# A graph network on one core: standardization in the two node layers moved between ScalarE and VectorE, the transposed x read in place, two weight matrices multiplied into one

**Trace summary.** The page is one execution under the profiler, slowest core; times in us unless marked ns, Lnnn a source line. Parts: engine busy times, 40 slices in busy tenths (PEclk is TensorE's granted clock), DMA queues, the critical chain, the costliest instruction groups (busy, mean ns, idle before and its releaser), DMA issues. The chain is left out here.

```text
span 3303.4 us, 64113 instructions
## 1 busy us (share of the span) xinstructions
PE 2432.7 (74%) x15525; PEld 2062.9 (62%) x15526; DVE 2072.9 (63%) x4709; ACT 832.0 (25%) x1142; POOL 2196.8 (67%) x2202
## 2 busy tenths in 40 slices
PE   6999999998999965666666666666666666666655
PEld 4777777776877755555555565555555665556653
DVE  9999999985333364555555555555555555555557
ACT  5555555541000021121212121211221121212121
POOL 0757556405777627777777777777777777777755
PEclk9999999998999977777777777777777777777777
DMA  6544444417887613333333333333333333333321
GB/s 160 176 170 171 156 172 161 158 59 244 283 286 275 240 62 94 94 96 94 95 94 95 94 95 94 95 95 95 94 94 95 94 95 94 95 94 96 94 66 30
DMA packets 215428, 416.57 MB, mean 126 GB/s; under 512 B 81203, under 2 KB 167196, under 8 KB 202062
## 3 DMA queue, kind: packets, MB, share of 16 engines
q0 software_dynamic: 103104, 198.02, 23.1%
q1 hardware_dynamic: 107950, 216.27, 18.9%
q10 hardware_dynamic: 4320, 1.65, 0.2%
HBM read 317.63 MB, written 98.11 MB: 126 GB/s over the span
## 5 line engine op out<-in xcount | busy, mean ns | idle before, releaser
L727 POOL DMA_INDIRECT room<-hidden_table,idx x1572 | 1487.0, 946 | 494.0 <-issue 493.1
L1030 PE MATMUL psum<-w_edge_sb,ea_sb 128*128 128x192 f32 x3232 | 920.1, 465 | 479.0 <-DVE room L1807 477.6
L1030 PEld LDWEIGHTS psum<-w_edge_sb,ea_sb 128*128 128x128 f32 x3232 | 850.4, 288 | 503.2 <-DVE room L1807 488.4
L828 PE MATMUL psum<-x,room 128*128 128x291 bf16 (+1 forms) x5488 | 765.7, 288 | 10.4 <-DVE x L1581 6.0
L687 POOL DMA_INDIRECT room<-x_table,row_index x480 | 535.1, 1115 | 328.6 <-issue 142.8
L1176 ACT ACTIVATE room<-room 128x768 f32<-128x768 f32 x404 | 335.9, 841 | 1397.3 <-DVE room L1807 1152.4
L828 PEld LDWEIGHTS psum<-x,room 128*128 128x128 f16 x5488 | 535.4, 98 | 168.4 <-DVE x L1581 7.3
L1807 DVE TENSOR_TENSOR room<-room,psum 128x768 f32<-128x768 f32 (+1 forms) x404 | 359.3, 931 | 408.1 <-DMA room<-hidden_table,idx 395.0
L1011 PE MATMUL psum<-ol,room 128*97 128x64 f32 x3224 | 336.7, 261 | 259.2 <-DVE ol L1828 259.2
L1011 PEld LDWEIGHTS psum<-ol,room 128*97 128x97 f32 x3224 | 312.6, 175 | 325.5 <-issue 280.2
L1138 ACT CAST room<-psum 128x784 f16<-128x784 f32 x448 | 362.1, 812 | 323.1 <-PE psum L821 322.2
(11 more groups left out here) (208 smaller groups left out, 1242.2 us busy)
## 6 DMA issues: line engine op xcount, KB each, us to landing
counts<-room SPq DMA_DIRECT2D x52, 1568.0 KB, 5.4
room<-counts SPq DMA_DIRECT2D x52, 1568.0 KB
key<-hidden_table SPq DMA_DIRECT2D x3000, 0.8 KB
key<-hidden_table ACTq DMA_DIRECT2D x2120, 0.8 KB
ea_sb<-in_ea SPq DMA_DIRECT2D x202, 128.0 KB, 2.4
room<-hidden_table,idx POOLq DMA_INDIRECT x1572
room<-x_table,row_index POOLq DMA_INDIRECT x480
hidden_table<-room SPq DMA_DIRECT2D x7, 672.0 KB, 3.5
```

Of the source, the lines that this page charges most:

```text
L727: pool.indirect_dma_start(hid[:, k, t, 0:D2], None, hidden_table, bass.IndirectOffsetOnAxis(ap=idx[:, k, t:t + 1].bitcast(U32), axis=0),). ...
L828: mm = nc.tensor.matmul(psum[0:CW, bank, 0:3 * width], slab[:, t * CW:(t + 1) * CW], x3[:, t, :, 0:width], start=(t == 0), stop=(t == NT - 1))
L1030: mm = nc.tensor.matmul(pre_ps[h][:, t, :], ea_sb[:, k, h * P:h * P + P], w_edge_sb[:, t, :], start=True, stop=True)
```

**Starting point.**

| what | before |
|---|---|
| median of 3 runs | 3305.85 us (3305.09 to 3313.89) |
| profiled execution, its own time | 3305.23 us |
| span of its profile | 3303.4 us |
| busy share PE / DVE / ACT / POOL | 74% / 63% / 25% / 67% |
| mean granted TensorE clock | 0.833 of full speed |
| node layer | about 1171 to 1234 us |
| edge pass | about 1234 to 3216 us |
| output layer | about 3216 to 3304 us |

**Computes.**

```python
def _L0(h, src, dst):                       # two rounds of a mean over neighbours
    neigh1 = mean_agg(h)
    neigh2 = mean_agg(neigh1)
    return 0.5 * neigh1 + 0.5 * neigh2

def _L1(x, src, dst, edge_attr, ...):
    edge_input = concatenate([x[src], edge_attr])
    messages = gelu(edge_input @ mW1 + mb1) @ mW2 + mb2
    gates = sigmoid(gelu(edge_input @ gW1 + gb1) @ gW2 + gb2)
    aggregated = segment_sum(messages * gates, dst)
    update = gelu(concatenate([x, aggregated]) @ uW1 + ub1) @ uW2 + ub2
    return layernorm(x + update) * ln_g + ln_b

x = layernorm(x + _L0(x, src, dst))
x = layernorm(x + _L1(x, src, dst, edge_attr, ...))
```

**Modification.** In the node layer VectorE computes mean and variance and, new, the product of minus the mean and 1/sqrt(variance) (`centre`); ScalarE standardizes in place with scale and bias, one instruction for each tile. xT gets a row of ones and feeds the hidden product, so the stage copy and the copy back to x_nm go. The hidden rows have two buffers, and the last chunk goes in two parts. GpSimd's memsets of ones lie between its powers. In the output layer the product of mW2 (with its bias) and the aggregate half of uW1 is formed once, late in the second count pass; the two matrix multiplications by them, with the copy between, become one. The x half of the first chunk's update no longer waits for the end of the edge pass. The update's PSUM and SBUF tiles have two buffers. ScalarE does the first standardization there, VectorE the second, and VectorE also the gain and shift of the last chunk. Unchanged are the two count passes but for the small product, and the edge pass.

The diff, cut to its core (declarations, stores and waits that follow from them are left out):

```diff
...
             pool.wait_ge(count2.done, 1)
+            for c in range(NC):
+                if c:
+                    pool.wait_ge(node2.rstd, c)
+                nc.gpsimd.memset(xT[D:DA, c * CN:(c + 1) * CN], 1.0).then_inc(s_bias_rows, 1)
+                pool.wait_ge(s_bias_rows, c + 1)
+                if c >= 2:
+                    pool.wait_ge(node2.normed, c - 1)
+                power(c % 2, c, node2.var, node2.rstd)
+            pool.wait_ge(node2.rstd, NC)
+            for n, one in enumerate((hid[:, :, :, D2:D2 + 1], updT[0][D:DA, :], updT[1][D:DA, :])):
...
+            for c in range(NC):
+                if c >= 2:
+                    pool.wait_ge(node3.normed, c - 1)
+                power(c % 2, c, node3.var, node3.rstd)
+                if c >= 1:
+                    affine(c - 1)
+                if c >= 2:
+                    outer_power(c - 2)
+            outer_power(NC - 2)
+            outer_power(NC - 1)
...
+                if isinstance(c, int) and c == NCC - 4:
+                    pe.wait_ge(s_weights, 176)
+                    nc.tensor.transpose(psum[0:D, 0, 0:DA], w_msg2_sb[:, :], ident[0:DA, 0:DA]).then_inc(s_both, 1)
+                if isinstance(c, int) and c == NCC - 2:
+                    pe.wait_ge(s_both_kept, 1)
+                    nc.tensor.matmul(psum[0:DA, 1, 0:D], w_msg2T[:, :], w_upd1a_sb[:, :], start=True, stop=True)\
+                        .then_inc(s_both, 1)
             over_chunks(pe, spread_chunk)
             put(count2, last, last % 2, D, 2 * GTURNS + 1)
+            pe.wait_ge(s_both_kept, 2)
...
+            def turn_x(n, c, a, b):
+                pe.wait_ge(node2.normed, n + 1)
                 if c:
                     pe.wait_ge(node2.x_kept, c)
+                for j in range(a, b):
+                    mm = nc.tensor.transpose(turned_x[0:D, j, :], x_nm[:, c * C + j, :], ident[:, :])
                 mm.then_inc(node2.x_turned, 1)
...
+            def hidden_part(n, c, a, b):
+                pe.wait_ge(node2.x_kept, n + 1)
+                pe.wait_ge(s_bias_rows, c + 1)
                 if c:
                     pe.wait_ge(node2.copied, c)
-                for j in range(C):
-                    mm = nc.tensor.matmul(hid_ps[:, j, :], stage_x[:, j, :], w_node_sb[:, :], start=True, stop=True)
+                for j in range(a, b):
+                    at = (c * C + j) * P
+                    mm = nc.tensor.matmul(hid_ps[:, j, :], xT[:, at:at + P], w_node_sb[:, :], start=True, stop=True)
                 mm.then_inc(node2.product, 1)
...
-            def second_message_layer(c):
...
+            def update_ps(c, q):
+                return psum[0:D, (0 if c % 2 else 2) + q, 0:CN // 2]
+            def first_update_layer(c):
+                if c >= 2:
+                    pe.wait_ge(node3.hidden, c - 1)
                 for q in range(2):
                     at = c * CN + q * (CN // 2)
-                    mm = nc.tensor.matmul(psum[0:D, q, 0:CN // 2], w_msg2_sb[:, :], acc[:, at:at + CN // 2],
-                                          start=True, stop=True)
-                mm.then_inc(node3.turned, 1)
-            def first_update_layer(c):
-                if c:
-                    pe.wait_ge(node3.hidden, c)
+                    nc.tensor.matmul(update_ps(c, q), w_upd1x_sb[:, :], xT[0:D, at:at + CN // 2], start=True, stop=False)
+                if c == 0:
+                    pe.wait_ge(pass3.done, 1)
                 for q in range(2):
                     at = c * CN + q * (CN // 2)
-                    nc.tensor.matmul(psum[0:D, 2 + q, 0:CN // 2], w_upd1x_sb[:, :], xT[:, at:at + CN // 2],
-                                     start=True, stop=False)
-                pe.wait_ge(node3.x_staged, c + 1)
-                for q in range(2):
-                    mm = nc.tensor.matmul(psum[0:D, 2 + q, 0:CN // 2], w_upd1a_sb[:, :],
-                                          aggT[:, q * (CN // 2):(q + 1) * (CN // 2)], start=False, stop=True)
-                mm.then_inc(node3.x_turned, 1)
+                    mm = nc.tensor.matmul(update_ps(c, q), w_both[:, :], acc[:, at:at + CN // 2], start=False, stop=True)
+                mm.then_inc(node3.x_added, 1)
...
+            pe.wait_ge(pre_added, 2 * NG)
+            first_update_layer(0)
             for c in range(NC):
-                first_update_layer(c)
                 if c + 1 < NC:
-                    second_message_layer(c + 1)
+                    first_update_layer(c + 1)
                 second_update_layer(c)
...
-            def copy_hidden(c):
-                act.wait_ge(node2.x_turned, c + 1)
-                nc.scalar.copy(stage_x[0:D, :, :], turned_x[0:D, :, :]).then_inc(node2.x_staged, 1)
-                nc.scalar.copy(xT[:, c * CN:(c + 1) * CN],
-                               psum[0:D, 2:4, :].rearrange("p b n -> p (b n)")[:, 0:CN]).then_inc(node2.x_kept, 1)
-                act.wait_ge(node2.product, c + 1)
-                if c:
-                    act.wait_ge(node2.stored, 16 * c)
-                nc.scalar.copy(hid_nm[:, :, :], hid_ps).then_inc(node2.copied, 1)
+            act.wait_ge(s_both, 1)
+            nc.scalar.copy(w_msg2T[:, :], psum[0:D, 0, 0:DA]).then_inc(s_both_kept, 1)
+            act.wait_ge(s_both, 2)
+            nc.scalar.copy(w_both[:, :], psum[0:DA, 1, 0:D]).then_inc(s_both_kept, 1)
+            def norm_x(n, c, a, b):
+                act.wait_ge(node2.scaled, c + 1)
+                for j in range(a, b):
+                    x_tile = x_nm[:, c * C + j, :]
+                    last = nc.scalar.activation(x_tile, x_tile, ACT.Identity, bias=centre[:, c % 2, j:j + 1],
+                                                scale=rstd[:, c % 2, j:j + 1])
+                last.then_inc(node2.normed, 1)
+            def keep_x(n, c, a, b):
+                act.wait_ge(node2.x_turned, n + 1)
+                nc.scalar.copy(xT[0:D, c * CN + a * P:c * CN + b * P],
+                               psum[0:D, 2:4, :].rearrange("p b n -> p (b n)")[:, a * P:b * P]).then_inc(node2.x_kept, 1)
+            def copy_hidden(n, c, a, b):
+                act.wait_ge(node2.product, n + 1)
+                if c >= 2:
+                    act.wait_ge(node2.stored[c % 2], 16 * (c // 2))
+                nc.scalar.copy(hid_rows[c % 2][:, a:b, :], hid_ps[:, a:b, :]).then_inc(node2.copied, 1)
...
-            for c in range(NC):
-                copy_hidden(c)
+            for n, part in enumerate(PARTS):
+                norm_x(n, *part)
+                if n:
+                    copy_hidden(n - 1, *PARTS[n - 1])
+                keep_x(n, *part)
+            copy_hidden(len(PARTS) - 1, *PARTS[-1])
...
+            def inner_norm(c):
+                act.wait_ge(node3.scaled, c + 1)
+                for j in range(C):
+                    last = nc.scalar.activation(out_nm[:, c * C + j, :], updated[c % 2][:, j, :], ACT.Identity,
+                                                bias=centre[:, c % 2, j:j + 1], scale=rstd[:, c % 2, j:j + 1])
+                last.then_inc(node3.normed, 1)
+            update_gelu(0)
+            update_gelu(1)
             for c in range(NC):
-                copy_aggregate(c)
-                update_gelu(c)
+                inner_norm(c)
+                if c + 2 < NC:
...
+            def scales(q, c, known, done):
+                dve.wait_ge(known, c + 1)
+                nc.vector.scalar_tensor_tensor(out=centre[:, q, :], in0=mean_var[:, q, :, 0], scalar=-1.0,
+                                               in1=rstd[:, q, :], op0=ALU.mult, op1=ALU.mult).then_inc(done, 1)
+            def standardize(q, chunk, done):
                 for j in range(C):
-                    last = nc.vector.tensor_scalar(to(j), chunk(j), mean_var[:, q, j, 0:1], rstd[:, q, j:j + 1],
+                    last = nc.vector.tensor_scalar(chunk(j), chunk(j), mean_var[:, q, j, 0:1], rstd[:, q, j:j + 1],
                                                    ALU.subtract, ALU.mult)
                 last.then_inc(done, 1)
...
-            def normed_x(c, before):
-                step, n = steps(dve, node2.step, before)
-                if c:
-                    dve.wait_ge(node2.x_turned, c)
-                standardize(node2, 0, c, at(x_nm, c), lambda j: t2[:, j, :], node2.normed)
-                dve.wait_ge(node2.normed, c + 1)
-                step(nc.vector.tensor_scalar(x_of(c), t2[:, :, :], 0.0, None, ALU.add))
-            K2 = 4
+                moments(c % 2, step, at(x_nm, c), node2.var)
             mix(0, 0)
-            for c in range(NC - 1):
-                first_moments(c, K2 * c + 1)
-                mix(c + 1, K2 * c + 3)
-                normed_x(c, K2 * c + 4)
-            first_moments(NC - 1, K2 * (NC - 1) + 1)
-            normed_x(NC - 1, K2 * (NC - 1) + 3)
-            dve.wait_ge(node2.step, K2 * NC)
+            for c in range(NC):
+                first_moments(c, 3 * c + 1)
+                if c + 1 < NC:
+                    mix(c + 1, 3 * c + 3)
```

(133 more changed lines are left out.)

64 lines of the change are left out of this document (24 added, 40 removed).

**Effect.** Change in run time: -0.29%.

The changed kernel takes 3297.33 us (median of 7 runs, 3293.21 to 3299.34) where the kernel before takes 3305.09 us in the same comparison (median of 7). The ratio is 0.9971, with a 95% interval of 0.9961 to 0.9982: faster by about 8 us, or 0.3%. The profiled execution of the changed kernel took 3299.34 us, the slowest of its seven. The forecast was 3284 us, 3275 to 3293.

The account below looks back on a forecast made before the run. VectorE was taken to bound both node stages, the gathers the untouched edge pass. Savings of 9 us (node layer) and 13 us (output layer), with about half a microsecond's cost, gave 22 us off: 3284 us, 3275 to 3293 in 8 of 10 cases.

Parts of the forecast that it names:

- 9 in the node layer: Node layer: 7 us saved over the chunks and two more from transposes that no longer wait for the memsets.
- 13 in the output layer: Output layer: about 9 us saved on VectorE's work and 4 us at the head.
- Not all of it is saved, because ScalarE becomes the limit: Node layer: ScalarE sets about 5.1 us a chunk, where VectorE took about 6.2; 7 us saved over the chunks.
- VectorE loses its 16 us: Node layer: the standardization (12.4 us) and the copy back (3.6) leave VectorE.
- The 2 us of transposes that no longer wait for the memsets: Node layer: transposes freed of the wait for the memsets save two us besides the 7 over the chunks.
- Seven small activations: Node layer: ScalarE gains seven activations a chunk, estimated at 0.3 us each, and loses the 0.90 us stage copy.
- The half microsecond for the weight product: Count pass: forming the weight product there costs about half a microsecond.
- Behind the first update 9 us: Output layer: VectorE loses 12.3 us, gains about 3; first chunks stall on GpSimd; about 9 us stay saved.
- comes close to the limit: Output layer: GpSimd, busy 43.38 us, comes close to the limit, and the first chunks stall on it.
- The head, 4 us forecast: Output layer's head: a copy (0.90 us) and one product (602 ns a matrix multiplication) go, x half early: 4 us.
- the x half is done early: Output layer's head: the x half of the update is done early, part of the 4 us saved there.
- The other side: Both node stages: TensorE at 1.2 GHz sets the pace, node layer some 11 us more, about 3317 us; slower had 0.02.

**Why the prediction was wrong.**

The change was forecast to save 22 us, 9 in the node layer and 13 in the output layer, for 3284 us (3275 to 3293). It saved 8: 3297.33 us against 3305.09, above the range. The direction was right, the size was not; and whether it is faster by over 0.3%, to which the prediction gave 0.92, is not settled by 0.29%, with 0.18 to 0.39% as the interval.

**What decides the measured outcome.** The output layer became 7.3 us shorter in the profile (87.3 to 80.0 us), as the first standardization left VectorE, whose busy time there fell by as much (62.07 to 54.67 us). No run undid that part alone, so this cause is read from the profiles. The node layer gave nothing (61.9 to 63.6 us), because moving the standardization to ScalarE closed a loop through three engines. VectorE's `centre` releases ScalarE (2.61 us for a chunk's seven instructions). TensorE turns ScalarE's result and, behind it in the queue, the neighbour sums of a later chunk. VectorE mixes those sums and writes the next `centre` behind them. One round took 6.24 us at a granted clock of 1.00 and 7.1 to 7.6 with TensorE at the 1.2 GHz level for a part, where VectorE alone had needed 6.2 to 6.5 before. With one line moved, so that TensorE turns the sums before the x, the later rounds fell to 4.9 us, the node layer to 53.2 us, and the kernel to 3286.14 us, where the kernel before took 3304.7: ratio 0.9946 (0.9932 to 0.9959).

**Which step failed.** The step was "Not all of it is saved, because ScalarE becomes the limit", with a round of 5.1 us and 7 us saved over the chunks. It counted each engine's work in a chunk and left out the order of TensorE's and VectorE's queues. The profiles of three kernels, with the node layer in three parts (us):

| part of the node layer | before | as changed | changed, sums turned first |
|---|---|---|---|
| to the first standardization by VectorE, or the first `centre` | 9.3 | 7.0 | 7.3 |
| the six rounds from there to the last chunk's | 37.7 | 38.5 | 32.5 |
| from there to the first gather | 14.9 | 18.1 | 13.4 |

So the rounds became 0.8 us longer, not 7 shorter; with the order mended they became 5.2 shorter, and ScalarE, busy for 4.58 us of a 4.88 us round, was the limit then. The size of the work was read nearly rightly and the dependence was not. That the mended stage as a whole is 8.7 us shorter than the one before, close to the 9 forecast, is in part luck: behind the last chunk the product into the hidden features took 4.85 us at the 1.2 GHz level before and 2.54 us at the 2.4 GHz level there.

In the kernel before, the sums stood behind the turned x in TensorE's queue in the same way; but x was standardized by VectorE itself, which then had the copy back and the next statistics to do until the sums came. From one of its rounds, in which VectorE mixes (L1695) without a wait:

```profile
1187.45 1.77 DVE L1683 TENSOR_SCALAR t<-x_nm,mean_var,rstd 128x96 f32<-128x96 f32 x7
...
1189.28 0.97 PE L984 MATMUL psum<-ident,t 128*96 128x128 f32 x7 [0.60 <-DVE t L1683]
...
1190.08 0.74 PE L974 MATMUL psum<-ident,acc 96*128 96x96 f32 x7
...
1191.88 0.85 DVE L1695 TENSOR_TENSOR t<-psum,inv_deg 128x672 f32<-128x672 f32 x1
```

**The other terms of the node layer.** That VectorE loses its 16 us was nearly right: its busy time fell by 14 (52.86 to 38.81). The 2 us of transposes that no longer wait for the memsets came: from the end of the count passes to the first mix it took 3.6 us before (1171.70 to 1175.30) and 1.3 after (1170.62 to 1171.90). Seven small activations were estimated at 0.3 us each and took 0.37 (2.61 for seven). By the Trainium skill, "ScalarE: Activation LUTs", section "What ACT_TABLE_LOAD costs", an activation takes 186 ns and 0.833 ns an element, each pointer operand adds about 93 ns, and neighbours overlap by as much; for 96 elements with two pointers that is an estimate of 0.45 us for one and 2.6 us for seven in a row. The trace agrees, with 0.454 us and 2.61. The half microsecond for the weight product does not show: the count passes took 1171.7 us in the profile before and 1170.6 in the one after.

**The output layer, 13 us forecast, 7.3 measured.** Behind the first update 9 us were forecast and 6.8 came (76.8 to 70.0 us). The missing part is a cost that was not counted: VectorE's addition of epsilon to seven variances, 0.17 us alone, took 1.3 to 1.5 us whenever GpSimd was at its gain or shift, and ended with it. With the addition written as a reduction it took 0.17 us each time, beside a gain or shift too. The sign of it was there in the kernel before: six additions took 0.53 us, and once the seven standardizations of a chunk took 4.35 us instead of 1.76:

```profile
3285.76 4.35 DVE L1683 TENSOR_SCALAR room<-room,mean_var,rstd 128x96 f32<-128x96 f32 x7
3285.97 1.60 POOL L743 TENSOR_TENSOR room<-room,ln_gb_sb 128x672 f32<-128x672 f32 x1 [0.25 <-DVE room L1683]
...
3287.72 1.62 POOL L743 TENSOR_TENSOR room<-room,x 128x672 f32<-128x672 f32 x1
```

From these rows an estimate is 4.8 us of such holds before. After, five additions and one product of `centre` make 7.6, so 2.8 us came on top, about what is missing. The Trainium skill says in "GPSIMD Engine Reference", section "8. Key points", that GpSimd shares its SBUF interfaces with VectorE, with "contention with DVE instructions in a 2-port perf mode or with two SBUF inputs". The trace agrees, with 1.45 us against 0.17 for the addition, and 1.56 against 0.17 for the product of `centre`, which has two such inputs. But freeing VectorE of both shortened the output layer by only 2.7 us in the profile, as waits for GpSimd took its place. That fits what the prediction said of GpSimd, that it "comes close to the limit".

**The head, 4 us forecast, 0.6 measured.** From the last window addition to the first update it took 10.6 us before and 10.0 after. The step "the x half is done early" failed: in TensorE's queue the product stood behind the last sums of the edge pass, so it started 0.35 us before VectorE's last window addition, where the product that it replaced had started 0.52 us behind that. It ran at the 1.2 GHz level (3.25 us for four). The second product of chunk 0 then waited 1.8 us behind the first of chunk 1. With these two exchanged, in a single execution, the head became 1.7 us shorter and chunk 1's update came 10.7 us behind chunk 0's instead of 4.9, so this order is not a mistake that can be mended for nothing.

**The other side.** The fear that TensorE, with less work, stays at the 1.2 GHz level and sets both stages' pace was not borne out as a cause of its own: the mean granted clock in the node layer was 0.73 of full speed before and 0.76 after, in the output layer 0.73 and 0.69, where TensorE's busy time fell from 50.1 to 40.2 us. In the node layer the clock made the loop longer, since TensorE's two turns, 1.5 to 2.9 us a round, lay on it now and had not before.

**What stays open.** The profiles are single executions, and that of the changed kernel is the slowest of its seven. The node layer in the changed kernel's order took 63.6 us there, and 59.5 and 59.2 in the profiles of two kernels that differ from it only in the output layer and in the form of two small instructions; about 3.6 us of that difference lie behind the last chunk, where TensorE had the 1.2 GHz level in the first. So the +1.7 us of the one profile is not the mean, and against one profile of the kernel before it stays open whether the stage as changed is a little longer or a little shorter. With the standardization alone put back on VectorE the stage took 58.2 us, so VectorE's 11 us of additional work did not make it longer, and taking back that part alone gains little. That the stage as changed gave nothing like 9 us, and that the order of the turns is why its rounds did not get shorter, is shown.

**What to carry to other kernels.**

When work moves from a busy engine to an idle one, the engine's new busy time is no forecast: follow one chunk's result through every queue, in the order in which each engine issues, until it comes back to the engine that started it, and see whether the round is longer than the busiest engine's work. An instruction meant to be early is only as early as what stands in front of it in its engine's queue. And beside busy GpSimd, look at the duration of VectorE's smallest instructions: one that ends with a GpSimd instruction each time was held.

**What the runs showed of the hardware.**

A VectorE addition of a constant to 128x7 numbers (0.17 us) was held to 1.3 to 1.5 us beside a GpSimd operation on two 128x672 tensors (1.60 us), and a product of two 128x7 tensors to 1.56 us; seven scalings of 128x96 took 4.35 us beside two such operations, where they take 1.76 us alone. Meanwhile statistics (128x96) and an addition with one operand in PSUM (0.85 us) ran beside such an operation at their usual time, and so did a reduction over 128x14 numbers (0.17 us). Seven activations of 128x96 with scale and bias from memory took 2.61 us on ScalarE, where seven scalings of the same size took 1.77 us on VectorE.
